# A sort's one-hots of source digits: sixteen small float16 compares with a tile scalar instead of two wide compares

### Which function is being tuned?

```python
row, col = (edge_index[0], edge_index[1])          # row: source, col: target
q_agg = segment_sum(h_q[col], row, num_segments=num_nodes)
scores = k_act[row] * q_agg[col]
mx = segment_max(scores, row, num_segments=num_nodes)[row]
ex = jnp.exp(scores - mx)
sm = segment_sum(ex, row, num_segments=num_nodes)[row]
alpha = ex / (sm + 1e-08)
h_prime = segment_sum(alpha.mean(axis=1)[:, None] * h_proj[col], row, num_segments=num_nodes)
```

### What was edited?

The three digit operands of a unit are copied to a small tile, a float16 copy of the counting row 0 to 127 is made once, and each of the 8 tiles gets its own compare for `high` and for `low`, with the digit as a per-partition scalar.

```diff
+        digits_row = m.sb("digits_row", [P, P], F16)
+        digits = m.sb("digits", [P, 2, 2, S])
+        digits_ready = m.sem("digits_ready")
...
                 dve.wait_ge(consts, 2)
+                link(dve.tensor_copy(digits_row[:], z.iota[:]))
...
                     dve.tensor_copy(key[:, p, :], z.srcF[:, cols])
-                    dve.tensor_tensor(high[:, p, :, :], bcast(z.srcHigh[:, cols], A), bcast_mid(tiles_row[:], S),
-                                      ALU.is_equal)
-                    dve.tensor_tensor(low[:, p, :, :], bcast(z.srcLow[:, cols], P), bcast_mid(z.iota[:], S),
-                                      ALU.is_equal).then_inc(onehots, 1)
+                    dve.tensor_copy(digits[:, p, 0, :], z.srcHigh[:, cols])
+                    dve.tensor_copy(digits[:, p, 1, :], z.srcLow[:, cols]).then_inc(digits_ready, 1)
+                    dve.wait_ge(digits_ready, u + 1)
+                    for j in range(S):
+                        dve.tensor_scalar(high[:, p, j, :], digits_row[:, 0:A], digits[:, p, 0, j:j + 1], None,
+                                          ALU.is_equal)
+                        ins = dve.tensor_scalar(low[:, p, j, :], digits_row[:], digits[:, p, 1, j:j + 1], None,
+                                                ALU.is_equal)
+                    ins.then_inc(onehots, 1)
```

More of the change, by code:

```diff
@@ L1333, in sort_by_source @@
         m = Mem(nc, ctx, "sort")
-        tiles_row = m.sb("tiles_row", [P, A])
+        tiles_row, digits_row = m.sb("tiles_row", [P, A]), m.sb("digits_row", [P, P], F16)
         earlier = m.sb("earlier", [P, P])
@@ L1339, in sort_by_source @@
         high = m.sb("high", [P, 2, S, A], F16)
-        key = m.sb("key", [P, 2, S])
+        key, digits = m.sb("key", [P, 2, S]), m.sb("digits", [P, 2, 2, S])
         src_rows = m.sb("source_rows", [P, 2, S * P])
```

### What did one profiled run look like?

One profiled execution on the slowest core, in us unless ns is written; L12 is line 12 of the kernel. 1 busy time (PEld: TensorE's weight loads), 2 busy tenths in 40 slices (PEclk: granted clock), 3 DMA queues, 4 the chain that ended last, 5 costly groups with the idle time before them and its releaser, 6 DMA issues. The chain is left out here.

```text
span 16766.4 us, 247480 instructions
## 1 busy us (share of the span) xinstructions
PE 8207.6 (49%) x48317; PEld 7113.9 (42%) x48318; DVE 7287.0 (43%) x20724; ACT 3629.9 (22%) x15224; POOL 9878.7 (59%) x9779
## 2 busy tenths in 40 slices
PE   5777777733344433333568734444224444344443
PEld 3666666633333433333456623333123333333333
DVE  3777777742222122222278856666652222222222
ACT  2666666610000000000000011111112222122222
POOL 2555555557777477777100077777347777477776
PEclk6888888866666565666588855555555655666565
DMA  1222222211111111111132223233111111111112
GB/s 52 68 66 68 67 69 66 69 44 49 49 49 49 36 49 49 49 49 49 10 97 90 90 82 96 95 96 96 63 38 50 50 50 51 40 50 50 51 51 52
DMA packets 508957, 1003.74 MB, mean 60 GB/s; under 512 B 221603, under 2 KB 273908, under 8 KB 508532
## 3 DMA queue, kind: packets, MB, share of 16 engines
q0 software_dynamic: 311840, 535.22, 12.4%
q1 hardware_dynamic: 197076, 468.07, 8.7%
HBM read 970.65 MB, written 31.97 MB: 60 GB/s over the span
## 5 line engine op out<-in xcount | busy, mean ns | idle before, releaser
L451 POOL DMA_INDIRECT sum_sage_rows<-tabH,sum_sage_index_stage x3232 | 3295.3, 1020 | 1035.7 <-issue 1018.0
L421 PE MATMUL sum_sage_acc<-sum_sage_rows,sum_sage_onehot 128*128 128x130 f32 (+1 forms) x8000 | 1724.9, 405 | 2631.9 <-DMA sum_sage_rows<-tabH,sum_sage_index_stage 2631.9
L421 PEld LDWEIGHTS sum_sage_acc<-sum_sage_rows,sum_sage_onehot 128*128 128x128 f32 x8000 | 1622.4, 311 | 2734.3 <-issue 2732.3
L707 POOL DMA_INDIRECT mlp_ga<-tabA,mlp_index_stage x1616 | 1619.5, 1002 | 1491.9 <-ACT mlp_index_stage L796 1032.7
L1383 POOL DMA_INDIRECT sorted_edges<-sort_record,sort_rank x1616 | 1707.7, 1057 | 561.2 <-issue 472.1
L451 POOL DMA_INDIRECT sum_attention_rows<-tabV,um_attention_index_stage x1616 | 1586.2, 982 | 517.4 <-issue 517.4
L451 POOL DMA_INDIRECT sum_gcn_rows<-tabX,sum_gcn_index_stage x1616 | 1580.6, 978 | 517.7 <-issue 517.7
L392 DVE TENSOR_TENSOR sum_sage_onehot<-sum_sage_local_keys,kept_iota_row 128x512 f32<-128x512 f32 x1000 | 688.5, 697 | 2549.2 <-PE sum_sage_acc L421 2534.8
L421 PE MATMUL sum_attention_acc<-um_attention_rows_scaled,sum_attention_onehot 128*128 128x128 f32 x4000 | 870.7, 409 | 1245.3 <-ACT um_attention_rows_scaled L473 1245.3
L421 PE MATMUL sum_gcn_acc<-sum_gcn_rows_scaled,sum_gcn_onehot 128*128 128x128 f32 x4000 | 857.5, 404 | 1253.9 <-ACT sum_gcn_rows_scaled L473 1253.9
L421 PEld LDWEIGHTS sum_attention_acc<-um_attention_rows_scaled,sum_attention_onehot 128*128 128x128 f32 x4000 | 818.0, 313 | 1298.1 <-issue 1297.2
(11 more groups left out here) (396 smaller groups left out, 16592.5 us busy)
## 6 DMA issues: line engine op xcount, KB each, us to landing
mlp_target_rows<-dst_row SPq DMA_DIRECT2D x202, 512.0 KB
query_sums_target_rows<-dst_row SPq DMA_DIRECT2D x202, 512.0 KB, 3.7
sort_target_rows<-dst_row SPq DMA_DIRECT2D x202, 512.0 KB
sort_source_rows<-src_row SPq DMA_DIRECT2D x202, 512.0 KB
sum_sage_rows<-tabH,sum_sage_index_stage POOLq DMA_INDIRECT x3232
mlp_ga<-tabA,mlp_index_stage POOLq DMA_INDIRECT x1616
sorted_edges<-sort_record,sort_rank POOLq DMA_INDIRECT x1616
sum_attention_rows<-tabV,um_attention_index_stage POOLq DMA_INDIRECT x1616
```

The lines of the kernel that those rows point to most:

```text
L421: pe.matmul(self.acc[:, bank, 0:self.width], self.onehot[:, j, :], row(j), start=j == 0, stop=j == S - 1).then_inc(self.product_done, 1)
L451: pool.indirect_dma_start(data[:, q, j, 0:C], None, source, bass.IndirectOffsetOnAxis(ap=stage[:, q, j:j + 1], axis=0),).then_inc(landed[q ...
L707: pool.indirect_dma_start(ga[:, p, j, :], None, tabA, bass.IndirectOffsetOnAxis(ap=stage[:, p, j:j + 1], axis=0),).then_inc(landed[p], 16)
```

### How long did it take before?

| | |
|---|---|
| median of 3 runs | 16749.04 us (16744.9 to 16749.72) |
| the profiled execution | 16768.22 us, its span 16766.4 us |
| busy over the span | PE 49%, weight load 42%, VectorE 43%, ScalarE 22%, GpSimd 59% |
| the sort's scatters on GpSimd | 1,616, 1707.7 us busy, 561.2 us idle before them |
| the sort's `low` compares on VectorE | 202, mean 1219 ns |
| the sort's `high` compares on VectorE | 202, mean 561 ns |

### What was predicted before the run?

VectorE's program order was taken to pace the sort: one-hots of about 3.1 us against 1.76 us add 270 us in 202 units, less 45 us absorbed by scatter waits, giving 16,975 us, range 16,870 to 17,090 us.

### Faster or slower?

Slower: a run takes 1.1% more time than it did.

| | before | after |
|---|---|---|
| median of 4 runs each | 16746.97 us | 16933.51 us (16904.93 to 16938.17) |
| ratio, 95% interval | | 1.0109 (1.0092 to 1.0127) |
| profiled execution's span | 16766.4 us | 16903.2 us |
| VectorE instructions | 20,724 | 23,957 |
| sort, first to last key copy on VectorE | 9617.0 to 11927.8: 2310.8 us | 9584.9 to 12051.3: 2466.4 us |

The kernel became 1.1% slower, 187 us between the medians. The two profiled executions lie 137 us apart; the one of before was about 20 us over its median, the one of after the lowest of its four. In these two the sort is 156 us longer. The change copies two digit operands per unit, high and low, and not three: the key copy was there before.

A forecast was written before the change was run, and what follows sets the result against it.

The forecast's parts named there:

- the one-hots lie on the path nearly one for one: In the sort's loop, VectorE's program order sets the pace and waits little, so added one-hot time lengthens the kernel almost fully.
- The fixed price of a small compare with a tile scalar: Sort one-hots: each of sixteen small compares was to cost 0.13 to 0.16 us besides its elements.
- Elements at a quarter to half of the old price: Sort one-hots: 1,416 elements per unit, at about 1.04 ns each before, were to take 0.37 to 0.75 us.
- Copies and the wait for the digits: Ahead of the sort's compares: two more copies and the wait until the digits land add 0.2 to 0.3 us.
- Total 1.3 us per unit: Sort one-hots on VectorE: about 3.1 us against 1.76 us per unit, 270 us more in 202 units.
- 45 us given back by shorter scatter waits: VectorE's scatter waits outside the long one, 96 us, can absorb part of the added time; 45 us taken off.
- The number: Whole kernel: forecast 16,975 us, range 16,870 to 17,090 us, with chance 0.88 of being slower.
- The way to be not slower: Sort one-hots: scalar fetch overlaps the preceding compare, giving 1.76 us, no change, 16,750 us; chance within 0.2% 0.07, faster 0.05.

### Why was the prediction right?

The main cause of the 187 us is that sixteen small compares with a tile scalar hold VectorE for 2.49 us per unit, where two wide ones held it for 1.61 us, in a loop that VectorE's order paces; and the tile scalar makes all of that difference. Sixteen spare compares of these shapes, added to the kernel before, cost 1.50 us per unit with a constant, less than the two wide ones, and 2.46 us with a scalar from a tile, and the two kernels lie 182 us apart. The copies of the digits and the wait for them add the rest, 0.27 us in the unit shown and 0.32 us in the mean.

- That the one-hots lie on the path nearly one for one: held. Over five kernels whose one-hots took VectorE 110 to 490 us more, the sort grew by that time, less 78 to 101 us of shorter waits for scatters, within 15 us. That VectorE waits little, the reason given for it, left out its largest idle time in the sort, 421.6 us in all before the look-up compares; it did no harm, as this time hardly changed.
- The fixed price of a small compare with a tile scalar, taken as 0.13 to 0.16 us from four instructions of another kind in another stage: held, at its lower end. With the elements at 0.37 us, (2.49 - 0.37) / 16 = 0.13 us; with a constant (1.50 - 0.37) / 16 = 0.07 us, which is what the wide compares showed too. The Trainium skill, in "Vector Engine (DVE) Microarchitecture Reference", section 5.2, gives about 75 ns fixed per built-in instruction after queue overlap; the form with a constant agrees with its 0.07 us, the form with a tile scalar is above it.
- Elements at a quarter to half of the old price: held. In float32, `low` takes 0.20 us and `high` 0.16 us start to start, 0.04 us for 79 more elements, half of the 1.04 ns that the wide compares paid; float16 saved a further 0.38 us on 1,416 elements, which is a quarter of 1.04 ns each, so it runs at about the other quarter. The Trainium skill, in "VectorE: DVE Perf Modes", the section on the perf-mode tier table, has `tensor_scalar` at 4x in bf16 and 2x in float32, and `tensor_tensor` in float32 at 1x; the quarter, the half and the full 1.04 ns here agree, with float16 in the place of bf16.
- Copies and the wait for the digits, 0.2 to 0.3 us: held. From the key copy to the first compare 0.34 us pass now and 0.07 us passed before, 0.27 us more; in the mean of all units 0.32 us.
- Total 1.3 us per unit, 270 us in all: somewhat too much, 1.15 us in the unit shown and 1.19 us in the mean, 240 us in all. The sixteen compares were put at about 2.85 us and took 2.49. Part of that came back by a slip: the sum for after leaves out the key copy (0.07 us) and the 0.08 us that the last compare's record lasts beyond the next start, while the 1.76 us for before hold both.
- 45 us given back by shorter scatter waits: mis-sized, 97 us were. The short waits all but vanish as soon as the loop grows by half a microsecond: with `high` alone put back to one wide compare, 0.47 us more per unit than before in the unit shown, they had fallen from 101 to 26 us.
- The number: in part luck. With these two terms as measured the sum gives 16,893 us, 41 us under the measured 16933.51 us, as far as the forecast of 16,975 us lay over it. Of what the sum lacks, about 13 us are longer waits in the sort, and 31 us lie outside the sort's stretch or in the difference between single executions and medians.
- The way to be not slower, that the fetch of the scalar overlaps the compare before it: did not happen. It would have needed the 1.50 us of the constant form; even then the one-hots would have taken 0.34 + 1.50 = 1.84 us against 1.68, by an estimate from these runs.

By parts, the 1.15 us are 0.70 us for `high` (1.18 against 0.48), 0.18 us for `low` (1.31 against 1.13) and 0.27 us ahead of them (means over all units: 0.68, 0.20 and 0.32 us). With `high` alone put back to one wide compare the kernel took 16770.51 us against 16724.09 us for the kernel before in the same set of runs: 49 elements per instruction are too few to earn back 0.13 us, 128 just fail to.

### What carries over to other kernels?

To trade one wide instruction for several small ones in a faster form, set the fixed time of each, start to start, against what its elements save: here 0.13 us with a tile scalar, 0.07 us without, against 0.78 ns saved per element at best, so by an estimate from these numbers a compare with a tile scalar breaks even with its eighth of the wide one, which has an eighth of 0.07 us fixed, at about 155 elements ((0.13 - 0.07 / 8) us / 0.78 ns), before any copies. Read that fixed time from back-to-back instructions with the same kind of operands in another stage; the kind of operand mattered more than the data type (0.96 against 0.38 us for sixteen compares). And where a second engine runs nearly as long as the loop, the first part of a slowdown is taken out of the waits for that engine, here up to 101 us; so a run that undoes part of a change must be judged by the first engine's time too, and not by the kernel's time alone.

### What did the hardware show that was not expected?

- A scalar read from a tile adds 0.06 us to an instruction even when the column was written long before and no instruction near it writes it (2.46 against 1.50 us for sixteen).
- Some compares are recorded as 0.38 or 0.49 us long while the next starts 0.15 us later as always; in the unit shown of the kernel after it is the third `high` and the `low` behind it. The means of the groups are therefore a poor guide. These two lines of the kernel after (busy, mean ns | idle before), grouped by form, would give sixteen times 0.28 us, 4.5 us per unit, where the starts give 2.49:

```profile
L1428 DVE TENSOR_SCALAR sort_low<-sort_digits_row,sort_digits 128x128 f16<-128x128 f16 x1616 | 423.4, 281 | 0.0
L1426 DVE TENSOR_SCALAR sort_high<-sort_digits_row,sort_digits 128x49 f16<-128x49 f16 x1616 | 408.0, 285 | 7.2
```

- A scatter on GpSimd takes longer when it starts while VectorE runs a wide two-tensor compare. Two neighbours from the kernel before, whose wide `low` compare ran from 10603.30 to 10604.51 us:

```profile
10602.37 0.96 POOL L1383 DMA_INDIRECT sorted_edges<-sort_record,sort_rank  x1 [0.30 <-issue]
10603.63 1.71 POOL L1383 DMA_INDIRECT sorted_edges<-sort_record,sort_rank  x1 [0.30 <-issue]
```

  Of the 1,616 scatters before, 199 start inside a wide compare and take 1639 ns in the mean; the other 1,417 take 975 ns. With `high` alone wide, 184 start inside one and take 1182 ns, the others 981 ns. After the change no wide compare is left, and the mean of all is 974 ns, against 1057 ns before. It is not the load: the two kernels with spare compares have longer loops than the change, keep the wide compares, and their scatters take 1084 and 1086 ns. Why a wide compare holds a scatter up was not tried.
